# Two gaps beside attention: group 0's rows and norm, the split expert weights, the tile list and the last routing placed in the tiles and in group 7

**Profiler page.** The page is one execution under the profiler, slowest core; times in us unless marked ns, Lnnn a source line. Parts: engine busy times, 40 slices in busy tenths (PEclk is TensorE's granted clock), DMA queues, the critical chain, the costliest instruction groups (busy, mean ns, idle before and its releaser), DMA issues.

```text
span 1743.3 us, 32406 instructions
## 1 busy us (share of the span) xinstructions
PE 1556.7 (89%) x10304; PEld 1428.9 (82%) x10304; DVE 1047.1 (60%) x3520; ACT 776.6 (45%) x2213; POOL 560.5 (32%) x828
## 2 busy tenths in 40 slices
PE   5497992999999999999999999999999999559992
PEld 5487991889888888988888888898888999458992
DVE  6777664455556565565655555565565555577785
ACT  1343553444444444444444444444444444325551
POOL 2765002322232333333233333223323223210175
PEclk9998995999999999999999999999999999779996
DMA  6392433000000000000000000000000101133485
GB/s 237 108 302 78 127 110 133 13 13 2 1 25 1 25 13 14 19 13 20 7 19 14 13 19 19 13 7 19 16 10 26 30 30 42 41 112 110 135 250 170
DMA packets 71568, 102.65 MB, mean 59 GB/s; under 512 B 9328, under 2 KB 59120, under 8 KB 71408
## 3 DMA queue, kind: packets, MB, share of 16 engines
q1 hardware_dynamic: 39536, 48.14, 9.0%
q0 software_dynamic: 12288, 33.57, 6.1%
q10 hardware_dynamic: 19584, 18.88, 3.1%
HBM read 58.48 MB, written 42.07 MB: 58 GB/s over the span
## 4 chain that ended last, share of the span: by engine, by line
PE 72%; DVE 14%; POOL 6%; issue 5%; ACT 2%; DMA 1%; DVEq 0%; SPq 0%; POOLq 0%; ACTq 0%
PE bank L428 16%; PE bank L429 15%; PE bank L430 15%; PE bank L564 6%; PE bank L582 5%; PE bank L571 5%; PE bank L563 3%; POOL hi_plain L1328 3%; PE bank L583 3%; POOL area L1342 2%; PE bank L474 1%; PE bank L441 1%; PE bank L504 1%; DVE wall_lo L876 1%; PE bank L451 1%
## 5 line engine op out<-in xcount | busy, mean ns | idle before, releaser
L1342 POOL TENSOR_TENSOR area<-area,rsum 128x128 f32<-128x128 f32 (+1 forms) x512 | 248.4, 505 | 769.7 <-DVE rsum L1162 769.5
L691 ACT ACTIVATE area<-bank 128x512 f32<-128x512 f32 (+1 forms) x528 | 283.1, 538 | 440.6 <-PE bank L430 230.4
L428 PE MATMUL bank<-wall_hi,xhi 128*128 128x256 f32 (+2 forms) x1088 | 357.6, 329 | 20.4 <-DVE xlo L1074 20.0
L783 ACT ACTIVATE area<-area,nmax 128x128 f32<-128x128 f32 (+1 forms) x512 | 228.0, 447 | 257.4 <-DVE nmax L1156 257.4
L1168 DVE COPY area<-bank 128x384 f32<-128x384 f32 x256 | 142.6, 557 | 326.0 <-PE bank L571 325.1
L430 PE MATMUL bank<-wall_hi,xlo 128*128 128x256 f32 (+2 forms) x1088 | 322.4, 296 | 0.0
L429 PE MATMUL bank<-wall_lo,xhi 128*128 128x256 f32 (+2 forms) x1088 | 321.6, 296 | 0.0
L1156 DVE CUSTOM_DVE_ANT_0 area<-bank,causal 128x128 f32<-128x128 f32 (+1 forms) x512 | 162.6, 355 | 136.5 <-PE bank L564 134.5
L428 PEld LDWEIGHTS bank<-wall_hi,xhi 128*128 128x128 f32 (+1 forms) x1088 | 209.5, 193 | 29.1 <-issue 26.9
L428 PE MATMUL bank<-xhi,wall_hi 128*128 128x512 f32 x512 | 213.4, 417 | 8.1 <-DVE xlo L1139 5.3
L429 PEld LDWEIGHTS bank<-wall_lo,xhi 128*128 128x128 f32 (+1 forms) x1088 | 210.1, 193 | 0.1
(11 more groups left out here) (147 smaller groups left out, 2860.4 us busy)
## 6 DMA issues: line engine op xcount, KB each, us to landing
area<-x_slots SPq DMA_DIRECT2D x144, 128.0 KB
y_rows<-area ACTq DMA_DIRECT2D x72, 256.0 KB
lo_plain<-ffn_w_dram SPq DMA_DIRECT2D x16, 608.0 KB, 6.9
resid<-x_dram SPq DMA_DIRECT2D x8, 512.0 KB, 7.4
lo_plain<-qk_w_dram SPq DMA_DIRECT2D x8, 512.0 KB
lo_plain<-vo_w_dram SPq DMA_DIRECT2D x8, 512.0 KB, 7.3
out_dram<-resid SPq DMA_DIRECT2D x8, 512.0 KB, 3.3
x_slots<-causal SPq DMA_DIRECT2D x17, 128.0 KB
```

Source lines behind the costliest of these rows:

```text
L428: mm(out_, a_hi, b_hi, start=start, stop=False, **kw)
L691: copy = lambda o, i: nc.scalar.activation(o, i, ACT.Copy)
L783: nc.scalar.activation(prob[b][:, cs], prob[b][:, cs], ACT.Exp, bias=nmax[:, b, i:i + 1], scale=-1.0, accum_out=psum_e[:, b, i:i + 1]).the ...
L1342: p.tensor_tensor(prob[b][:, cs], prob[b][:, cs], rsum[:, b, i:i + 1].to_broadcast([P, w]), ALU.mult).then_inc(norm_done, 1)
```

**Old kernel.**

| | before |
|---|---|
| median of 3 runs | 1745.28 us (1744.3 to 1745.38) |
| the profiled execution | 1745.1 us, span 1743.3 us |
| TensorE busy, share of the span | 1556.7 us, 89% |
| VectorE busy | 1047.1 us, 60% |
| ScalarE busy | 776.6 us, 45% |
| GpSimd busy | 560.5 us, 32% |

**Task.**

```python
def ffn(x, gate_up_proj, down_proj, router_w):
    h = x.reshape(-1, D)
    probs = softmax(h @ router_w.T)
    vals, idx = top_k(probs, 2)
    vals = vals / vals.sum(axis=-1, keepdims=True)
    ...
    for gup, dp, cw in experts:
        gate, up = split(h @ gup.T, 2)
        acc += cw[:, None] * (silu(gate) * up @ dp.T)

x = x + 0.5 * ffn(layernorm(x))
x = x + attention(layernorm(x))     # 16 sequences of 256, 16 heads, causal
x = x + 0.5 * ffn(layernorm(x))
```

**Modification.**

- Ahead of attention: the result rows of group 0 are gathered by `y_rows[0:tiles * P]` once the first 32 tiles are stored, added at tiles 42, 43, 50 and 51, normed at tiles 53 and 57 and transposed at tiles 61 and 63. The first chunk of value and output weights is loaded into a free part of `area` at tile 69 and split behind the last tile; the others are split one by one in the heads of group 0.
- The search for result rows (`result_rows`, five steps) is cut into `rows_find` and `rows_out`. For groups 1 to 7 of the first FFN it moves from the tiles to heads 2 and 3 of the group before; in the second FFN it runs in tiles 20 to 43.
- Behind attention: six of the eight expert chunks are split in heads 5 to 14 of group 7, two behind the last head. The list of the first 32 tiles is made in heads 12 to 14. Norm, routing and the rest of the list of group 7 run in tiles 0 to 18 of the second FFN (`last_route`).
- To free a PSUM bank for this, `ht_ps` has one bank and no longer two. Final adds and stores start one tile later.

The diff, cut to its core:

```diff
 MT = -(-((TOPK * B * S + E * (P - 1)) // P) // UNROLL) * UNROLL
-FIRST = 24
-LISTS = (FIRST, MT - FIRST)
+FIRST = (24, 32)
 LEVELS = G + 1
 TO_TILE = 1.5 * 2 ** 23 * P
-ADD_AT = 49
-OUT_AT = 57
+FIRST_ADDS = (42, 43, 50, 51)
+CHUNK_ORDER = (0, 7, 1, 2, 3, 4, 5, 6)
+CHUNK_HEADS = (5, 7, 8, 10, 12, 14)
+ADD_AT = 50
+OUT_AT = 58
...
 
         banks = [bank(f"bank{i}") for i in range(8)]
-        turn_ps, gu_ps, ht_ps, dn_ps = banks[0:2], banks[2:4], banks[4:6], banks[6:8]
...
+        turn_ps, gu_ps, ht_ps, dn_ps = banks[0:2], banks[2:4], banks[4], banks[5:7]
...
-                tile_list(f, 0)
...
-                    if i == FIRST:
+                    if i == FIRST[f]:
...
-                    if i == 4:
+                    zero_at = (4, 18)[f]
+                    if i == zero_at:
                         sp.wait_ge(end_done, f + 1)
-                    if 4 <= i < 4 + E:
-                        zero_end(i - 4)
-                    if i == 16:
+                    if zero_at <= i < zero_at + E:
+                        zero_end(i - zero_at)
+                    if i == (16, 24)[f]:
                         tile_list(f, 1)
                     if f == 0 and 6 <= i < 6 + 2 * QK_CHUNKS and i % 2 == 0:
                         load_qk(i // 2 - 3)
+                    if f == 0 and i == MT - 3:
+                        sp.wait_ge(xnt_ps_done, la_pair(0) + 2)
+                        sp.dma_start(raw_first, vo_w[:, 0:VO_CHUNK]).then_inc(s_raw_vo[0], 16)
                     if f == 1 and i >= OUT_AT and (i - OUT_AT) % 5 == 0:
...
+            tile_list(0, 0)
             ffn_tiles(0)
 
-            sp.wait_ge(y_done, MT)
-            for c in range(VO_CHUNKS):
+            sp.wait_ge(down_done, MT)
+            for c in range(1, VO_CHUNKS):
                 load_vo(c)
-            for c in range(E):
-                sp.wait_ge(k_done, (G - 1) * NH + min(NH, -(-FFN_CHUNK * (c + 1) // (2 * KT * DH))))
+            for c in CHUNK_ORDER:
+                if c < 7:
+                    sp.wait_ge(k_done, (G - 1) * NH + min(NH, -(-FFN_CHUNK * (c + 1) // (2 * KT * DH))))
                 if c >= 6:
                     sp.wait_ge(wo_done, 2 * ((G - 1) * NH + 4))
                 load_ffn(1, c)
-            sp.wait_ge(s_done, 2 * G * NH)
+                if c == 4:
+                    tile_list(1, 0)
+            sp.wait_ge(wo_done, 2 * ((G - 1) * NH + 10))
             ffn_tiles(1)
...
-                if not early(n, 2):
-                    pe.wait_ge(hlo_done, n - 1)
+                if not early(n, 1):
+                    pe.wait_ge(hlo_done, n)
                 for c in range(2):
-                    last = nc.tensor.transpose(ht_ps[u % 2][0:HC, c * P:(c + 1) * P], hid[u][:, c * HC:(c + 1) * HC], ident[:])
+                    last = nc.tensor.transpose(ht_ps[0:HC, c * P:(c + 1) * P], hid[u][:, c * HC:(c + 1) * HC], ident[:])
                 last.then_inc(ht_done, 1)
...
+            def last_route(i):
+
+                q, r = lr_pair(G - 1), RB + G - 1
+                if i == 4:
+                    ln_transpose(q, xn_at[0:2], (route_step, route_at(r)))
+                if i == 5:
+                    ln_transpose(q + 1, xn_at[2:4])
+                if i == 6:
+                    pe.wait_ge(xnt_done, q + 2)
+                    router(q, 0, ln_ps, 0)
+                if i == 7:
+                    router(q + 1, 1, ln_ps, 2 * E)
+                if i == 12:
+                    ranks(r, TILES, ln_ps)
...
+                    if f == 1 and i == 3:
+                        pe.wait_ge(wo_added, 2 * NH * G)
                     if i >= 2:
                         down(f, i - 2, (u - 2) % UNROLL, at[i - 2])
+                    if f == 0 and i == 61:
+                        ln_transpose(la_pair(0), first_at[0:2], (logits_done, RB * RP))
+                    if f == 0 and i == 63:
+                        ln_transpose(la_pair(0) + 1, first_at[2:4])
+                    if f == 1:
+                        last_route(i)
...
             def project(done, ps, w, h, freed, H):
                 pe.wait_ge(freed, H)
                 for k in range(KT):
+                    if H == 0:
+                        pe.wait_ge(xlo_done, k + 1)
                     last = three(ps[:], wqk[0][:, h, w, k, :], wqk[1][:, h, w, k, :], xhi[:, k, :], xlo[:, k, :], k == 0, k == KT - 1)
                 last.then_inc(done, 1)
...
-            ln_transpose(la_pair(0), xn_at[0:2], (y_done, MT))
-            ln_transpose(la_pair(0) + 1, xn_at[2:4])
             pe.wait_ge(qk_lo, QK_CHUNKS)
-            pe.wait_ge(xlo_done, KT)
             head(0, 0, prev=False, prev2=False)
             head(1, 1, prev2=False)
             attention_group(0, True, False)
...
                 attention_group(a, True, True)
             attention_group(G - 1, False, True)
 
-            q = lr_pair(G - 1)
-            ln_transpose(q, xn_at[0:2], (route_step, route_at(RB + G - 1)))
-            ln_transpose(q + 1, xn_at[2:4])
-            pe.wait_ge(xnt_done, q + 2)
-            router(q, 0, ln_ps, 0)
-            router(q + 1, 1, ln_ps, 2 * E)
-            ranks(RB + G - 1, TILES, ln_ps)
-            pe.wait_ge(wo_added, 2 * NH * G)
             ffn_tiles(1)
...
-            def x_split(m, used):
+            def x_split(m, *used):
 
                 act.wait_ge(xnt_done, la_pair(m) + 2)
-                act.wait_ge(*used)
                 for k in range(KT):
+                    if k < len(used):
+                        act.wait_ge(*used[k])
                     copy(xhi[:, k, :], xnt[:, k, :]).then_inc(xhi_done, 1)
...
+            def last_route(i):
+
+                q, r = lr_pair(G - 1), RB + G - 1
+                if i == 4:
+                    xnt_copy(q, 0, (list_step, list_at(1, 1)))
+                if i == 5:
+                    xnt_copy(q + 1, 1)
+                if i == 10:
+                    gap(r, TILES)
...
+                    if f == 1:
+                        last_route(i)
+                    if f == 0 and i in (61, 63):
+                        xnt_copy(la_pair(0) + (i - 61) // 2, (i - 61) // 2, (logits_done, RB * RP))
...
+                    if a == 0 and h % 2 == 0 and h // 2 + 1 < VO_CHUNKS:
+                        split_vo(h // 2 + 1)
...
+                    if a == G - 1 and h in CHUNK_HEADS:
+                        split_ffn(1, (CHUNK_ORDER[CHUNK_HEADS.index(h)],))
...
+                else:
+                    split_ffn(1, CHUNK_ORDER[6:])
...
-            split_vo()
-            for i in range(2):
-                xnt_copy(la_pair(0) + i, i, (logits_done, RB * RP))
-            x_split(0, (down_done, MT))
-            act.wait_ge(split_lo, E + VO_CHUNKS)
+            x_split(0, (gu_done, MT), (down_done, MT))
+            split_vo_first()
             head(0, 0, prev=False)
+            split_vo(1)
+            stored(act, 0, MT)
             head(1, 1)
             attention_group(0, True, False)
             for a in range(1, G - 1):
                 attention_group(a, True, True)
             attention_group(G - 1, False, True)
 
-            act.wait_ge(wo_done, 2 * NH * G)
-            q = lr_pair(G - 1)
-            xnt_copy(q, 0, (logits_done, routed_pairs(RB + G - 1)))
-            xnt_copy(q + 1, 1)
-            split_ffn(1, range(0, 6))
-            gap(RB + G - 1, TILES)
-            split_ffn(1, range(6, E))
             ffn_tiles(1)
 
...
+            def split_first():
+                dve.wait_ge(split_hi, E + 1)
+                w = slice(VO_AT, VO_AT + VO_CHUNK)
+                v.tensor_tensor(wall[1][:, w], raw_first, f32(wall[0][:, w]), ALU.subtract).then_inc(split_lo, 1)
+
...
-            def result_rows(f, g):
+            def rows_scratch(f):
+                w, j = xnt[:].rearrange("p k t -> p (k t)"), E * spans(f)
+                return w[:, 0:2 * TILES], w[:, 2 * TILES:4 * TILES], \
+                    w[:, 4 * TILES:4 * TILES + 2 * TILES * j].rearrange("p (t j) -> p t j", j=j)
+
+            def rows_find(f, g):
 
                 step = stepper(rows_step, 5 * (f * G + g), [0])
-                t0, j = g * TILES, E * spans(f)
-                w = area[:, 2752:3392] if f else area[:, 3776:4224]
-                slots, less = w[:, 0:2 * TILES], w[:, 2 * TILES:4 * TILES]
-                big = w[:, 4 * TILES:4 * TILES + 2 * TILES * j].rearrange("p (t j) -> p t j", j=j)
-                mid = lambda i: spans_at[f][:, i, 0:j].unsqueeze(1).to_broadcast([P, 2 * TILES, j])
+                slots, _, big = rows_scratch(f)
+                at = spans_at[f][:, 0, 0:E * spans(f)].unsqueeze(1).to_broadcast([P, 2 * TILES, E * spans(f)])
+                step(v.tensor_copy(slots.rearrange("p (s t) -> p s t", s=2), slot_u[:, :, g * TILES:(g + 1) * TILES]))
+                step(v.tensor_tensor(big, slots.unsqueeze(2).to_broadcast([P, 2 * TILES, E * spans(f)]), at, ALU.is_ge))
+
+            def rows_out(f, g):
+
+                step = stepper(rows_step, 5 * (f * G + g), [2])
```

(170 more changed lines are left out.)

2 lines of the change are left out of this document (1 added, 1 removed).

**After the run.** The kernel now needs 3.0% less time.

| | before | after |
|---|---|---|
| median | 1745.33 us (1744.3 to 1745.92) | 1691.82 us (1690.45 to 1697.14) |
| ratio to before | | 0.9701 (0.9685 to 0.9717) |
| span of the profiled execution | 1743.3 us | 1688.4 us |
| TensorE busy | 1556.7 us, 89% | 1553.6 us, 92% |

What follows compares the result with a forecast made beforehand. The prediction took TensorE to bound the kernel nearly everywhere except in the two gaps beside attention. Its terms, -29 - 30 + 3 + 1 = -55 us, gave about 1690 us, between 1678 and 1703.

Steps and rivals of the forecast that it cites:

- main cause: In the two gaps beside attention, 34.8 us and 40.3 us, a serial chain of engines other than TensorE sets the end.
- first term: First gap, 34.8 us: some 2 us stay, transposes, adds and norm cost the tiles about 4 us; -29 us.
- term for attention: Attention: chunk splits, early list and row search mostly fit beside VectorE's and ScalarE's work; +3 us.
- second term: Second gap, 40.3 us: some 3.5 us stay, 37 us go, part paid in tiles 0 to 18; -30 us.
- moved blocks of VectorE steps: Second tiles: seven or eight longer blocks, from 17 us or so of VectorE steps moved in, cost perhaps 7 us.
- TensorE's own work: Second tiles: the router's and transposes' own TensorE time costs 3 us.
- row search cut into halves: Second tiles: cutting the row search in halves gives 3 us back.
- The end: Final adds, which come later: 1 us added.
- way to a slower kernel: Moved pieces hold TensorE whole, some 36 us; group 7's late list and scatter stop tile 32 another 25; about 1751 us; chance 0.02.

**Why the prediction was right on the total and wrong in two of its terms.**

The forecast was 1690 us (1678 to 1703), as a sum of -29 us at the first gap and the first tiles, -30 at the second gap and the second tiles, +3 in attention and +1 at the end; measured were 1691.8 us, and in the traces -48.8, -34.6, +26.1 and +2.4.

**The main cause is as forecast.** The kernel was 53.5 us faster because two serial chains, 34.9 us and 40.3 us in which TensorE had next to nothing to do, now run beside tiles and heads; 2.5 us and 5.1 us are left of them. With the first put back (group 0's gathers, additions and norm behind the first tiles) the kernel took 1726.0 us and not 1691.8, and its gap was 36.0 us again; with the norm and routing of group 7 put back ahead of the second tiles it took 1708.3 us. This second chain costs 21.1 us when it stands alone and 7.6 us of tile time when it runs in the tiles. In the gaps TensorE had half its clock as well: the windows of the two old gaps have 2.2 of 34.8 us and 6.2 of 38.5 us busy, at 0.53 and 0.50 of full speed, about the 1.2 GHz level:

```profile
264.00:298.80 34.80, 2.20 (x9) 1.46 (x9) 17.15 (x30) 11.13 (x13) 11.90 (x10) 0.53 0.44 158
1504.10:1542.60 38.50, 6.16 (x32) 5.21 (x32) 27.77 (x105) 10.24 (x11) 10.11 (x10) 0.50 0.13 41
```

**The first term held for the gap and missed for the tiles.** It said that the gap shrinks to some 2 us (it shrank to 2.5) and that the tiles pay 4 us for the transposes, adds and norm. They gained 16.4 us. The work that came into them did cost little: 2.3 us from tile 32 on, by the run with it put back. The step that failed is that the forecast counted only what came into the first tiles, not what left them: the search for the result rows of seven groups. That search had cost 17 us there (with it put back, the first tiles ended at 264.9 us and no longer at 247.5). Two of its pieces ran while GpSimd split the query and key weights, and VectorE's product of two SBUF operands took 2.45 us and not 0.42, ending just behind a GpSimd instruction of 2.40 us; TensorE stood 4.0 and 4.5 us and then ran at a lower clock (0.77 of full speed on average from 128 to 156 us, 1.00 with the two apart). With GpSimd's split merely held back until the search was over, the kernel before fell from 1744.2 to 1732.5 us and its first tiles ended 13.7 us earlier; clear of the split a piece of the search costs 0.7 to 1.0 us. The Trainium skill states this in SBUF — State Buffer, section Who interferes with whom: a VectorE instruction with two SBUF inputs contends with a GpSimd instruction that reads SBUF, the one that issues second blocks until the first is done, and on trn2 a reduction does not contend. The trace agrees: the product began 0.23 us after the GpSimd instruction, took 2.45 us and ended 0.28 us behind it, and the reduction beside a cast kept its 0.42 us.

**The term for attention was nearly nine times too small: +3 us forecast, +26.1 measured.** It read room from busy shares (VectorE busy 55%, ScalarE 46% of a stretch). The engines work in order, so what counts is what an added piece stands in front of. Of the 26.1 us, 17.4 belong to the row search (with it in quiet tiles instead, attention took 1213.9 us). The largest part of that is not even VectorE's time: GpSimd had to wait for the row numbers before it issued four gathers of 1.25 us each, and these then stood ahead of the softmax scaling that TensorE needs. With the gathers one head later attention fell from 1231.3 to 1220.0 us and TensorE's wait for the scaling from 24.2 to 10.9 us, at the same VectorE work. The other 8.7 us lie mostly in group 7 (6.7 us, at the heads with the early list and one chunk split); TensorE's longest stop there, 2.4 us, was for a copy of VectorE that stood behind the last steps of that list. These were not taken apart further.

**The two misses cancelled.** The search left the tiles for 17 us and came into attention for 16: with it back in its old tiles the kernel took 1691.65 us, the same as after. The attention beyond that, some 9 us for 3 forecast, was offset by the second tiles, which grew by 0.6 us for 7 forecast. So the total was hit by luck: against the forecast, -20 us in the first tiles, -6 in the second, +23 in attention and +4 in the gaps and at the end add up to nothing. The same change with the search in tiles 34 to 52, clear of GpSimd's split, took 1681.6 us, and with only the gathers one head later 1680.1 us.

**The second term was near and its parts were not.** The second gap shrank by 35.2 us (37 forecast). For the tiles it had +7 for the moved blocks of VectorE steps, +3 for TensorE's own work and -3 for the row search cut into halves, a net +7; measured +0.6. The moved chain cost 7.6 us there and not 10, and the rest of the change gave back 7.0 us and not 3. The forecast put 17 us of VectorE steps into the tiles, but 6.4 of them (1527.0 to 1533.4 us in the trace of the kernel before) are the list of the first tiles, which runs in attention and was counted there as well. And it priced a whole piece of the search at 0.8 us from TensorE's idle time. The chain of the kernel before gives the period of four tiles with one piece in them:

```profile
1556.70 0.42 PE bank L428
...
1566.35 0.42 PE bank L428
...
1576.10 0.42 PE bank L428
...
1585.70 0.42 PE bank L428
```

That is 9.7 us on average against 8.5 for four quiet tiles, so 1.2 us a piece, of which the idle time of TensorE shows only 0.8. In halves the search costs 0.3 us a group, so eight groups give back some 7 us.

**The end** came 2.4 us later after the last product, not 1 us; this was not tested.

**The way to a slower kernel** that the forecast named, every moved piece holding TensorE for its whole length, did not come: a chain of 21.1 us cost 7.6 us in the tiles.

**What to carry to other kernels.**

A serial chain beside a bound engine is worth moving even into engines that are 75% busy, if it is cut into short pieces: a chain of 21.1 us cost 7.6 us in the tiles, and the same search 1.2 us of them in one piece and 0.3 us in two. Price a move at both ends: what leaves a stage is worth what it cost there, which can be far above its quiet duration. And before a piece goes into a stage with idle time, follow each engine that waits for its result, since that engine's next job, not the busy share, sets the cost; here one line, the gather one head later, was worth 11 us of attention.

**What the runs showed of the hardware.**

- VectorE's 128x256 float32 product of two SBUF operands took 0.42 us alone and 2.45 us behind a GpSimd subtraction of 2.40 us; even a 128x8 cast stretched, from 0.16 us to 0.72 and 1.39 us. Instructions of VectorE with an operand in PSUM kept their 0.33 to 0.43 us in the same stretch.
- Two stops of TensorE of 4.0 and 4.5 us took the mean granted clock of 28 us down to 0.77; with the stops gone it was 1.00.
- An indirect DMA of 128 rows of 1 KB held GpSimd for 0.94 to 1.10 us and 0.30 us until the next one, so four of them kept it from other work for 5 us.
